# Three index transfers from ScalarE's DMA queue to GpSimd's, and half of the index arithmetic later in VectorE's program

## The diff under test

The three transfers that bring the indices to all 128 partitions are issued by GpSimd, behind its first memset and ahead of the memsets of the constants, and no longer by ScalarE ahead of the first weights. The index arithmetic is cut in two behind `field_at`: `place_of`, `inv` and the final `coef` are computed after VectorE's work for the sixth pair of the first layer (j == 5), ahead of the transposes of the biases. The sync engine waits for one event of `order_ready` in place of three.

```diff
@@ block.sync
-        sp.wait_ge(order_ready, 3)
+        sp.wait_ge(order_ready, 1)
         fields = registers.load(field_at[0:1, 2:SPARE + 1], SPARE - 1)
@@ block.gpsimd
         nc.gpsimd.memset(land[:, 0, :], 0.0).then_inc(zeros_ready, 1)
 
+        for first, src in ((0, not_idx), (2, and_pairs.rearrange("(o a) b -> o (a b)", o=1)), (6, or_pairs)):
+            n = src.shape[1]
+            pool.dma_start(idx_i[:, first:first + n], src.to_broadcast([P, n])).then_inc(idx_landed, DMA)
@@ block.scalar
-        for first, src in ((0, not_idx), (2, and_pairs.rearrange("(o a) b -> o (a b)", o=1)), (6, or_pairs)):
-            n = src.shape[1]
-            act.dma_start(idx_i[:, first:first + n], src.to_broadcast([P, n])).then_inc(idx_landed, DMA)
         load_spread(act, wn1, 0, 0, half_cols(0), FILLS[0, (0, 0), 0])
@@ block.vector, order_fields
             nc.vector.tensor_copy(field_at, coef).then_inc(order_ready, 1)
+            return then, over_fields
+
+        def place_pairs(then, over_fields):
+
             then(nc.vector.tensor_tensor(grid_b[:, 0:FIELDS, :], hit.rearrange("p f n -> p n f"),
                                          over_fields(place, FIELDS), ALU.mult))
@@ block.vector, the program
-        order_fields()
+        then, over_fields = order_fields()
         for p in range(2):
             turn_negated(0, p)
@@
                     if layer == 0 and j == 5:
+                        place_pairs(then, over_fields)
                         turn_biases()
```

## What the kernel has to compute

```python
x_not = take(field_vectors, not_idx, axis=1)                 # 2 fields
t  = tanh(relu(x_not @ Wn1 + bn1) @ Wn2 + bn2)
iv = field_vectors.at[:, not_idx, :].set(t)

def pair_fuse(pairs, W1, b1, W2, b2):
    v = concatenate([take(iv, pairs[:, 0], axis=1), take(iv, pairs[:, 1], axis=1)], axis=-1)
    return relu(v @ W1 + b1) @ W2 + b2

and_out = pair_fuse(and_pairs, Wa1, ba1, Wa2, ba2)           # 2 pairs
or_out  = pair_fuse(or_pairs, Wo1, bo1, Wo2, bo2)            # 1 pair
remaining = 1 - (fields that stand in and_pairs or or_pairs)
count = 3 + remaining.sum()
out = (and_out.sum(axis=1) + or_out.sum(axis=1) + einsum('bfh,f->bh', iv, remaining)) / count
```

## The kernel as it stood

| | |
|---|---|
| time, median of 3 (lowest to highest) | 506.99 us (506.92 to 507.36) |
| the profiled execution: its own time, its span | 508.94 us, 506.9 us |
| TensorE busy in matmuls | 493.9 us (97%) |
| VectorE, ScalarE, GpSimd busy | 370.6, 223.8, 74.0 us |
| granted TensorE clock, mean | 0.993 |
| VectorE busy from 28 to 52 us, of 24.00 us | 23.81 us |
| TensorE busy in the same 24.00 us | 22.67 us |
| GpSimd, one 512 KB transfer of `wn2` issued (mean of 3) | 1.223 us |

### Profiler output for the unedited kernel

The page is one execution under the profiler, slowest core; times in us unless marked ns, Lnnn a source line. Parts: engine busy times, 40 slices in busy tenths (PEclk is TensorE's granted clock), DMA queues, the critical chain, the costliest instruction groups (busy, mean ns, idle before and its releaser), DMA issues.

```text
span 506.9 us, 5942 instructions
## 1 busy us (share of the span) xinstructions
PE 493.9 (97%) x2134; PEld 401.5 (79%) x2134; DVE 370.6 (73%) x379; ACT 223.8 (44%) x265; POOL 74.0 (15%) x107
## 2 busy tenths in 40 slices
PE   8889999999999999999999999999999999999995
PEld 3667788887888888878888888888888888888884
DVE  4799989657789546485686769675787788886654
ACT  1255466646456635253544635432322263433430
POOL 6000001112000063995250000000000000000000
PEclk9899999999999999999999999999999999999998
DMA  8999207998521799797896225843233296223323
GB/s 158 225 224 212 56 27 174 272 234 163 139 73 41 192 224 210 114 149 111 185 230 166 84 83 129 191 114 108 83 105 103 84 212 162 83 91 117 114 54 83
DMA packets 73645, 70.69 MB, mean 139 GB/s; under 512 B 10592, under 2 KB 49552, under 8 KB 73616
## 3 DMA queue, kind: packets, MB, share of 16 engines
q1 hardware_dynamic: 65184, 57.17, 47.4%
q0 software_dynamic: 7680, 12.61, 14.9%
q10 hardware_dynamic: 752, 0.53, 0.5%
HBM read 68.19 MB, written 2.10 MB: 139 GB/s over the span
## 4 chain that ended last, share of the span: by engine, by line
PE 77%; DVE 7%; DMA 7%; SPq 5%; issue 2%; POOL 1%; ACT 1%; ACTq 0%
PE acc L983 77%; DMA tiles<-in_L_rec_Wa 3%; DMA tiles<-in_L_rec_Wn 3%; SPq L287 2%; SPq L255 2%; DVE w_lo L689 2%; DVE x_lo L694 1%; DVE tiles L744 1%; DVE tiles L651 1%; POOL tiles L418 1%; SPq L125 1%; DVE tiles L961 1%; DVE tiles L957 1%; DVE w_lo L686 1%; DVE tiles L740 0%
## 5 line engine op out<-in xcount | busy, mean ns | idle before, releaser
L983 PE MATMUL acc<-x_hi,w_hi 128*128 128x512 f32 x704 | 274.9, 392 | 5.7 <-DVE x_lo L694 3.5
L983 PE MATMUL acc<-x_lo,w_hi 128*128 128x512 f32 x704 | 274.1, 389 | 0.0
L983 PE MATMUL acc<-x_hi,w_lo 128*128 128x512 f32 x704 | 273.9, 389 | 0.0
L983 PEld LDWEIGHTS acc<-x_hi,w_hi 128*128 128x128 f32 x704 | 132.9, 189 | 37.1 <-issue 9.4
L983 PEld LDWEIGHTS acc<-x_hi,w_lo 128*128 128x128 f32 x704 | 132.3, 188 | 27.5
L983 PEld LDWEIGHTS acc<-x_lo,w_hi 128*128 128x128 f32 x704 | 132.3, 188 | 27.3
L545 ACT CAST w_hi<-w_raw 128x1024 fp32r<-128x1024 f32 x39 | 40.9, 1048 | 112.2 <-PE acc L983 108.8
L689 DVE TENSOR_TENSOR w_lo<-w_raw,w_hi 128x1024 fp32r<-128x1024 f32 x39 | 47.7, 1222 | 55.9 <-ACT w_hi L545 55.9
L694 DVE TENSOR_TENSOR x_lo<-tiles,x_hi 128x1024 fp32r<-128x1024 f32 x68 | 82.9, 1219 | 0.2 <-issue 0.2
L551 ACT CAST x_hi<-tiles 128x1024 fp32r<-128x1024 f32 (+1 forms) x68 | 71.3, 1049 | 8.6 <-DVE tiles L651 4.9
L543 ACT CAST w_hi<-w_raw 128x512 fp32r<-128x512 f32 x48 | 27.4, 619 | 68.1 <-PE acc L983 62.2
(11 more groups left out here) (68 smaller groups left out, 176.9 us busy)
## 6 DMA issues: line engine op xcount, KB each, us to landing
tiles<-in_r_field_vectors SPq DMA_DIRECT2D x48, 256.0 KB, 7.7
w_raw<-in_L_rec_Wo SPq DMA_DIRECT2D x64, 128.0 KB, 2.7
w_raw<-in_L_rec_Wa SPq DMA_DIRECT2D x60, 128.0 KB, 2.8
landing<-in_r_field_vectors SPq DMA_DIRECT2D x24, 256.0 KB, 5.7
w_raw<-in_L_rec_Wa POOLq DMA_DIRECT2D x48, 128.0 KB, 8.0
w_raw<-in_L_rec_Wa SPq DMA_DIRECT2D x8, 512.0 KB, 3.8
w_raw<-in_L_rec_Wo SPq DMA_DIRECT2D x8, 512.0 KB, 3.8
tiles<-in_L_rec_Wn SPq DMA_DIRECT2D x24, 128.0 KB, 6.7
```

What stands on the lines that cost most here:

```text
L983: return nc.tensor.matmul(banks[:, b, :], w[:, b * P:(b + 1) * P], x_tile, start=start, stop=stop, skip_group_check=True)
```

## Measured

Change in run time: +0.93%.

| | before | after |
|---|---|---|
| median (lowest to highest) | 507.45 us (506.92 to 507.95), 6 executions | 512.06 us (510.22 to 514.31), 6 executions |
| ratio, 95% interval | | 1.0093 (1.0064 to 1.0121) |
| profiled execution: its own time, its span | 508.94, 506.9 us | 513.35, 511.3 us |
| TensorE busy; mean granted clock | 493.9 us; 0.993 | 496.4 us; 0.988 |
| VectorE busy | 370.6 us | 370.7 us |

The kernel became 0.93% slower, about 4.7 us, and its executions now lie 4.1 us apart in place of 1.0. VectorE does the same amount of work.

The account below looks back on a forecast made before the run. The prediction took VectorE to set the pace up to the seventh pair and TensorE to bound what follows. Its sum was 506.99 + 2.4 - 0.4 = 509.0 us; it forecast 508.9 us, range 507.6 to 509.8.

Parts of the forecast that it names:

- the base: Starting time of the prediction's sum, the kernel before the change, taken as 506.99 us.
- VectorE sets the pace up to the seventh pair: First layer, 28 to 52 us: VectorE, busy 23.81 of 24.00 us, was said to pace the kernel, not TensorE.
- The moved arithmetic costs 2.4 us: Behind the sixth pair, the second half of the index arithmetic would start the seventh pair about 2.4 us later.
- What follows is bound by TensorE and shifts with it: From the seventh pair on, TensorE works without a gap for 47.85 us, so the 2.4 us delay carries on.
- Issuing the first weights 1.38 us sooner gives back 0.4 us: At the start, ScalarE's weights issue at 0.75, not 2.13 us; 0.4 of that 1.38 us gain reaches VectorE's chain.
- The indices arrive about 2 us later and the first half ends near 10.5 us, ahead of the field: At the start, GpSimd's issues delay the indices some 2 us; the 3.6 us first half still ends before 12.29.
- The later stalls may swallow what is left: Second layer, around 104 us: weight stalls swallow 1 us after a 1.38 us gain, ending at 506.9; within 0.2%: chance 0.14.

## Afterwards

### Why the prediction was wrong in size

Main cause: 2.34 us of index arithmetic were moved from a stretch in which VectorE waited for a transfer into the one stretch in which VectorE sets the pace, ahead of the seventh pair (a pair is a group of 24 matmuls). TensorE then stands idle for 2.5 us. In both traces taken with this gap its clock fell to 1.2 GHz behind it, and the next 216 matmuls took 1.6 us more; how many executions lose that no run shows. With the index transfers left on their old queue and only the arithmetic moved, the kernel took 511.06 us against 507.7, 0.56% more (0.35 to 0.77), of the whole 0.93% (0.64 to 1.21; 507.45 to 512.06 us in medians). With only the queue of the index transfers changed the kernel took 508.26 us, 0.14% more (0.03 to 0.25), which leaves 0.23%, within the intervals and without a cause of its own.

The forecast was 508.9 us in 507.6 to 509.8, slower (its terms add up to 509.0); measured were 512.06 us, slower. The direction and the delay of VectorE were right. Two terms failed: the gain of 0.4 us for the earlier weights, where the queue alone cost 0.7 us, and TensorE's rate behind the gap, taken as unchanged, where two traces show 1.6 us lost. Of the 3.2 us that were missed, 0.5 is the base (506.99 us, where six executions gave 507.45), 1.1 the queue and 0.4 the moved arithmetic in the median (2.8 us for 2.4). Another 1.2 us, which only the two changes together show, is within the intervals and stays open. Point by point:

- "VectorE sets the pace up to the seventh pair." Right. With the same instructions, cut the same way, in VectorE's wait for weights at 22 us, the kernel was 0.15% slower (0.03 to 0.27), against 0.56% behind the sixth pair.
- "The moved arithmetic costs 2.4 us." Right as a delay: with only the arithmetic moved TensorE's start moved by 2.18 us, and three of six executions lay 1.6 to 2.3 us above the kernel before.
- "What follows is bound by TensorE and shifts with it." Here a term was missing, the clock. In the traces of the changed kernel and of the one with only the arithmetic moved the gap of 2.47 and 2.45 us is followed by matmuls 0.43 us apart in place of 0.23, and the next 216 took 50.87 and 50.83 us in place of 49.23. The other three executions with only the arithmetic moved lay between 512.09 and 512.49 us, but their mean granted clock (0.995 to 0.996) was not below that of the faster three (0.993 to 0.994), so the fall is not shown as what parts them. The trace of before had a hint: its granted clock was 0.83 from 12 to 22 us, behind a gap of 2.00 us ahead of the first pair.
- "Issuing the first weights 1.38 us sooner gives back 0.4 us." Wrong in sign. The step that failed here was the assumption that the index transfers cost the same on either queue and only move in time. On GpSimd's queue they landed 4.2 to 5.2 us after issue in place of 2.6 to 3.4, took up to four times as much of the DMA engines, and fell together with the first field and weights. From 4 to 7 us, 68 packets of GpSimd's queue took 50.2% of the engines, where 138 took 5.4% before; from 5 to 6 us 34 GB/s were moved in place of 167. The field landed at 13.27 in place of 12.29, and VectorE's chain started 0.78 us late (24.96 in place of 24.18). The weights did come sooner: ScalarE's first cast of them started at 6.21 in place of 7.60. But the next step waits for the field. Its transfers were issued at 3.20 us, and not from 4.83 as the prediction had it, and still landed later. The queue alone made the kernel 0.7 us slower (0.2 to 1.3). The direction of the landing times is what the Trainium skill, "DMA: Bandwidth & Descriptors", section "Specifications", states, a first byte after about 1 us on GpSimd's path and about 0.6 us on that of the sync engine and ScalarE. The times to landing differ by more here, 1.6 to 1.8 us in the trace of the changed kernel and 0.9 to 1.7 with the queue alone changed.
- "The indices arrive about 2 us later and the first half ends near 10.5 us, ahead of the field." They arrived 2.7 us later (7.80 against 5.08), and the half ended at 11.39, still ahead of 13.27. This held, with less room.
- "The later stalls may swallow what is left." They did in part. In the trace of the changed kernel the stall for transfers near 214 us is gone and gave back 1.45 us: it was 5.91 us behind at 124.25 (118.34 before) and 4.46 us at the last matmul. But the piece of the chain around the stall at 118 us had first grown by 1.13 us, so the stalls moved this sum little. In the trace with the queue alone changed the start of the seventh pair was 0.54 us late and the last matmul not late at all.

The sum as it should have stood, from the traces: 2.3 for VectorE, 0.8 for the start, 1.6 for the clock where it falls, which is 3.1 or 4.7 us; the profiled spans differ by 4.4 us (511.3 against 506.9). The sum is of this pair of traces, each of an execution 1.3 to 1.5 us above its median.

Left open: with the arithmetic behind the tenth pair the kernel was 0.38% slower (0.23 to 0.52), though its one trace, of the fastest execution, shows no idle time of TensorE from the seventh pair up to 178 us. Also not priced by itself is the clock's part in the median. With ten extra products in the gap the clock stayed up in the trace, but the kernel was 0.67% slower (0.53 to 0.80), no faster than without them, so it is not shown that the fall costs the median anything. Doing in two pairs the products of the high parts first, which do not wait for VectorE, cut the gap to 0.64 us and the loss to 0.37% (0.21 to 0.53), and a new gap of 1.00 us came up ahead of the tenth pair, since VectorE was still behind; this interval overlaps that of the arithmetic moved alone (0.35 to 0.77).

### What to carry to other kernels

Small work on an engine is free only where that engine waits; before moving it, find in the timeline a stretch in which it has more idle time than the work takes, and check that its results are early for the pairs that follow. Price a new gap of TensorE by its length, and name what a fall of the clock behind it would take (1.6 us in two traces here) as a term of its own that need not come in every execution. Transfers of a few kilobytes to all partitions need not be neutral in their queue: issued from GpSimd here, just as the large transfers began, they went with a field that landed about 1 us later.

### What the runs showed of the hardware

- TensorE's clock fell behind gaps of about 2.0 to 3.2 us, but not behind each. It fell behind 2.00, 2.45, 2.47, 2.66, 2.86 and 3.15 us; it did not behind 1.87, 2.01, 2.57, 2.61 and 2.63 us in other traces, nor behind the gaps of 0.64 and 1.00 us. The gaps of 2.57, 2.61, 2.63 and 2.66 us stand at the same place, with TensorE starting again at 28.87 to 29.04 us, in four kernels that do not differ up to there, and only the last was followed by a fall. So one program can be expected to have executions with and without it.
- The fall need not start with the first matmul behind the gap. With the arithmetic in VectorE's early wait, TensorE started at 29.21 behind a gap of 2.86 us, at the full rate, and the half rate came at 29.99. It cost at most 0.4 us there: TensorE had slack of some tenths in each of the next pairs, worked on without a pause and, counted by its matmuls, began the seventh pair by 52.7 at the latest, where it began at 52.34 before. Timeline of that kernel:

```profile
29.21 0.47 PE L988 MATMUL acc<-x_hi,w_hi 128*128 128x512 f32 x1 [2.86 <-DVE x_lo L694]
29.99 0.63 PE L988 MATMUL acc<-x_hi,w_hi 128*128 128x512 f32 x1
```

- The sync engine's read of `not_idx` into registers ended sooner when ScalarE's index transfers were gone: the field's first transfer was issued at 3.20 in place of 4.83 us, and at 3.18 with the queue alone changed, while it stayed at 4.78 with only the arithmetic moved.
